# Block ends begun every 12 groups over four accumulator banks, in a split-precision graph layer

**Profiler page.** One profiled execution on the slowest core, in us unless ns is written; L12 is line 12 of the kernel. 1 busy time (PEld: TensorE's weight loads), 2 busy tenths in 40 slices (PEclk: granted clock), 3 DMA queues, 4 the chain that ended last, 5 costly groups with the idle time before them and its releaser, 6 DMA issues.

```text
span 739.5 us, 9862 instructions
## 1 busy us (share of the span) xinstructions
PE 715.9 (97%) x3200; PEld 591.1 (80%) x3200; DVE 648.1 (88%) x601; ACT 552.6 (75%) x440; POOL 42.7 (6%) x20
## 2 busy tenths in 40 slices
PE   4999999999998999999999999999999999999995
PEld 3778888787786888888888888888888888888884
DVE  5989999998888899898999989899898999889894
ACT  5877777786877777787776877777787776877772
POOL 0000000000000010100101010010100101010010
PEclk9999999999999999999999999999999999999998
DMA  9999999999998999999999999999999999999920
GB/s 355 417 419 419 419 418 417 423 421 421 407 389 316 402 376 397 377 384 414 352 404 362 390 404 367 410 357 388 376 375 421 361 393 352 396 405 350 418 110 14
DMA packets 42071, 277.24 MB, mean 375 GB/s; under 512 B 4800, under 2 KB 4928, under 8 KB 9536
## 3 DMA queue, kind: packets, MB, share of 16 engines
q1 hardware_dynamic: 39600, 272.91, 92.6%
q10 hardware_dynamic: 2448, 4.03, 1.4%
HBM read 272.73 MB, written 4.19 MB: 374 GB/s over the span
## 4 chain that ended last, share of the span: by engine, by line
PE 71%; DMA 14%; DVE 7%; ACT 4%; issue 2%; SPq 1%; ACTq 0%; DVEq 0%
PE y_acc L460 70%; DMA adj_raw<-adj_groups 14%; DVE adj_low L315 5%; ACT adj_high L200 3%; PE agg L439 1%; DVE stats L349 1%; ACT x_stage L254 1%; DVE x_stage L340 0%; ACT rows L254 0%; SPq L150 0%; DVE rows L340 0%; DVE mean_gap L357 0%; SPq L165 0%; ACTq L261 0%; DVE factor L384 0%
## 5 line engine op out<-in xcount | busy, mean ns | idle before, releaser
L315 DVE TENSOR_TENSOR adj_low<-adj_raw,adj_high 128x2048 fp32r<-128x2048 f32 (+1 forms) x261 | 580.6, 2252 | 71.0 <-ACT adj_high L200 69.6
L200 ACT ACTIVATE adj_high<-adj_raw 128x2048 fp32r<-128x2048 f32 (+1 forms) x261 | 488.4, 1884 | 139.9 <-PE y_acc L460 106.6
L460 PE MATMUL y_acc<-adj_high,x_high 128*128 128x512 f32 x1024 | 401.7, 392 | 15.3 <-DVE adj_low L315 15.2
L460 PE MATMUL y_acc<-adj_low,x_high 128*128 128x512 f32 x1024 | 399.2, 390 | 0.0
L460 PE MATMUL y_acc<-adj_high,x_low 128*128 128x512 f32 x1024 | 399.0, 390 | 0.0
L460 PEld LDWEIGHTS y_acc<-adj_high,x_high 128*128 128x128 f32 x1024 | 192.6, 188 | 59.1 <-issue 10.7
L460 PEld LDWEIGHTS y_acc<-adj_high,x_low 128*128 128x128 f32 x1024 | 192.6, 188 | 40.2
L460 PEld LDWEIGHTS y_acc<-adj_low,x_high 128*128 128x128 f32 x1024 | 192.7, 188 | 39.0
L507 POOL TENSOR_TENSOR residual<-x_high,x_low 128x512 f32<-128x512 f32 x16 | 42.5, 2657 | 666.0 <-DVE rows L340 300.9
L254 ACT ACTIVATE x_stage<-x_stage,shift,rstd 128x128 f32<-128x128 f32 x30 | 12.4, 484 | 16.4 <-DVE shift L390 16.4
L254 ACT ACTIVATE rows<-rows,shift,rstd 128x128 f32<-128x128 f32 x32 | 13.2, 484 | 12.8 <-DVE shift L390 12.8
(11 more groups left out here) (24 smaller groups left out, 46.7 us busy)
## 6 DMA issues: line engine op xcount, KB each, us to landing
adj_raw<-adj_groups SPq DMA_DIRECT2D x254, 1024.0 KB, 7.8
x_stage<-x_rows SPq DMA_DIRECT2D x16, 256.0 KB, 17.1
adj_raw<-adj_groups SPq DMA_DIRECT2D x4, 512.0 KB, 5.9
out_rows<-rows ACTq DMA_DIRECT2D x8, 256.0 KB, 6.4
out_rows<-x_stage ACTq DMA_DIRECT2D x7, 256.0 KB, 6.3
out_rows<-x_stage SPq DMA_DIRECT2D x1, 256.0 KB, 2.0
weights<-w_agg ACTq DMA_DIRECT2D x1, 64.0 KB, 5.0
gate_logits<-gate_w ACTq DMA_DIRECT2D x1, 32.0 KB, 3.1
```

The source lines that it names most:

```text
L200: nc.scalar.activation(adj_high[:, ring_slot, part], adj_raw[:, slot, part], ACT.Copy).then_inc(high_ready, end - first)
L315: nc.vector.tensor_tensor(adj_low[:, g % RING, part], adj_raw[:, g % SLOTS, part], adj_high[:, g % RING, part].bitcast(F32), ALU.subtract)\
L460: last = nc.tensor.matmul(y_acc[:, bank, :], x_part[:, chunk, :], adj_part[:, g % RING, part], start=(chunk == 0 and n == 0), stop=(chunk ...
```

**Timings so far.**

| what | value |
|---|---|
| time, median of 3 runs | 741.53 us (741.43 to 741.6) |
| the profiled execution's own time | 741.32 us |
| its span | 739.5 us |
| TensorE (PE) busy | 715.9 us (97%), 3200 matmuls |
| VectorE (DVE) busy | 648.1 us (88%) |
| ScalarE (ACT) busy | 552.6 us (75%) |
| GpSimd (POOL) busy | 42.7 us (6%) |
| DMA | 277.24 MB, mean 375 GB/s |
| granted TensorE clock, mean | 0.997 |

**Computes.**

```python
# x: 8192x128 f32, adj: 8192x8192 f32, w: 8192, W_agg: 128x128
agg = relu((adj @ x) @ W_agg)
s = sigmoid(w)[:, None]
y = x + s * agg + (1.0 - s) * x
out = (y - mean(y)) / sqrt(var(y) + 1e-5)      # over each row of 128
```

**Modification.** The ends of all blocks now follow one table, `AT`, which is `ALONE` with 4 taken from every step, counted from the group at which the end begins. The end of block b begins at group max(16(b+1)+4, 50+12b) of the whole run: 50, 62, 74, 86, 98, 110, 122, 134 for blocks 0 to 7, and from block 8 on at group 4 of the next stream, as before. Before, the ends began (copy of y) at groups 52, 56, 68, 72, 84, 100, 116, 132, 148. Blocks 0 to 8 take the four banks of `y_acc` in turn, later ones banks 2 and 3; before, banks 0 and 3 alternated from block 3 on. Streams 3 to 9 are written out, and the loop starts at stream 10 (before: 3 to 5, and 6). The same edits are made on ScalarE, VectorE and TensorE.

```diff
-BANKS = WOVEN + 1
+BANKS = 4
-ALONE = Steps(copy=4, product=4, gate=8, mix=9, stats=10, root=12, invert=13, normalize=14, store=15)
-EARLY = Steps(copy=4, product=4, gate=8, mix=8, stats=8, root=10, invert=10, normalize=11, store=11)
-LATE = Steps(copy=8, product=8, gate=12, mix=12, stats=12, root=14, invert=14, normalize=15, store=15)
+AT = Steps(copy=0, product=0, gate=4, mix=5, stats=6, root=8, invert=9, normalize=10, store=11)
+SPACING = 12
+End = namedtuple("End", "b parity bank begins")
+def end_begins(b):
+    return max(GROUPS * (b + 1) + RING, WOVEN_GROUPS + 2 + SPACING * b)
+STEADY = 10
+def bank_of(b):
+    return b % BANKS if b < STEADY - 1 else 2 + b % 2
+def ends_in(s):
+    return [End(b, b % 2, bank_of(b), end_begins(b) - GROUPS * s) for b in range(BLOCKS)
+            if -AT.store <= end_begins(b) - GROUPS * s < GROUPS]
...
             def stream(s, ending, last=False):      # ScalarE; VectorE likewise
                 for g in range(GROUPS):
-                    for b, parity, bank, at, woven in ending:
-                        if g == at.copy:
+                    for b, parity, bank, begins in ends:
+                        if g == begins + AT.copy:
...
-            stream(3, [(0, 0, 0, EARLY, True), (1, 1, 1, LATE, True)])
-            stream(4, [(2, 0, 2, EARLY, True), (3, 1, 3, LATE, False)])
-            stream(5, [(4, 0, 0, ALONE, False)])
-            with act.Fori(3, BLOCKS // 2 - 1) as pair:
-                stream(2 * pair, [(2 * pair - 1, 1, 3, ALONE, False)])
-                stream(2 * pair + 1, [(2 * pair, 0, 0, ALONE, False)])
+            for s in range(WOVEN, STEADY):
+                stream(s, ends_in(s))
+            with act.Fori(STEADY // 2, BLOCKS // 2 - 1) as pair:
+                stream(2 * pair, [End(2 * pair - 1, 1, 3, RING)])
+                stream(2 * pair + 1, [End(2 * pair, 0, 2, RING)])
...
             def stream(s, bank, ends):              # TensorE
+                if isinstance(s, int):
+                    before = [b for b in range(s) if bank_of(b) == bank]
+                    if before:
+                        pe.wait_ge(y_copied, TILES * (before[-1] + 1))
+                else:
+                    pe.wait_ge(y_copied, TILES * (s - 1))
```

More of the change, by code:

```diff
@@ L40, with groups_until @@
         [(b, g) for b in range(WOVEN, BLOCKS) for g in range(GROUPS)]
-BANKS = WOVEN + 1
+BANKS = 4
 X_SLOTS = 4
 Steps = namedtuple("Steps", "copy product gate mix stats root invert normalize store")
-ALONE = Steps(copy=4, product=4, gate=8, mix=9, stats=10, root=12, invert=13, normalize=14, store=15)
-EARLY = Steps(copy=4, product=4, gate=8, mix=8, stats=8, root=10, invert=10, normalize=11, store=11)
-LATE = Steps(copy=8, product=8, gate=12, mix=12, stats=12, root=14, invert=14, normalize=15, store=15)
+AT = Steps(copy=0, product=0, gate=4, mix=5, stats=6, root=8, invert=9, normalize=10, store=11)
[4 more added lines that the diff above has]
+STEADY = 10
+assert all(end_begins(b) == GROUPS * (b + 1) + RING for b in range(STEADY - 1, BLOCKS))
+assert all(end_begins(b) + AT.store < GROUPS * STEADY for b in range(STEADY - 1))
+def bank_of(b):
+    return b % BANKS if b < STEADY - 1 else 2 + b % 2
+assert all(end_begins(b) < GROUPS * c for c in range(WOVEN, BLOCKS) for b in range(c)
+           if bank_of(b) == bank_of(c))
+def ends_in(s):
+    return [End(b, b % 2, bank_of(b), end_begins(b) - GROUPS * s) for b in range(BLOCKS)
+            if -AT.store <= end_begins(b) - GROUPS * s < GROUPS]
+def groups_until(b):
+    if isinstance(b, int) and b < WOVEN:
+        return WOVEN_GROUPS - WOVEN + b + 1
+    return GROUPS * (b + 1)
 def build(nc, adj_groups, x_rows, gate_w, w_agg, out_rows):
@@ L223, in split_x_high, with copy_y @@
                   .then_inc(x_high_ready, GROUP_CHUNKS)
-            def copy_y(b, bank, first=0, end=TILES, woven=False):
-                act.wait_ge(group_used, WOVEN_GROUPS if woven else GROUPS * (b + 1))
+            def copy_y(b, bank, first=0, end=TILES):
+                act.wait_ge(group_used, groups_until(b))
                 nc.scalar.activation(y_t[:, first:end, :].rearrange("d t p -> d (t p)"),
@@ L262, in store, with stream @@
                    .then_inc(out_stored[parity], 16)
-            def stream(s, ending, last=False):
+            def stream(s, ends, last=False):
                 for g in range(GROUPS):
-                    for b, parity, bank, at, woven in ending:
-                        if g == at.copy:
[L268 to L271, removed]
+                    for b, parity, bank, begins in ends:
+                        if g == begins + AT.copy:
+                            copy_y(b, bank)
+                        if g == begins + AT.gate:
+                            gate_agg(b, parity, has_stored=not isinstance(b, int) or b >= 2)
+                        if g == begins + AT.root:
                             root(b)
-                        if g == at.normalize:
+                        if g == begins + AT.normalize:
                             normalize(b, parity, TILES)
-                        if g == at.store:
+                        if g == begins + AT.store:
                             store(b, parity)
@@ L292, in _ @@
             act.wait_ge(gate_ready, 1)
-            stream(3, [(0, 0, 0, EARLY, True), (1, 1, 1, LATE, True)])
-            stream(4, [(2, 0, 2, EARLY, True), (3, 1, 3, LATE, False)])
-            stream(5, [(4, 0, 0, ALONE, False)])
-            with act.Fori(3, BLOCKS // 2 - 1) as pair:
-                stream(2 * pair, [(2 * pair - 1, 1, 3, ALONE, False)])
-                stream(2 * pair + 1, [(2 * pair, 0, 0, ALONE, False)])
-            stream(LAST - 1, [(LAST - 2, 1, 3, ALONE, False)])
-            stream(LAST, [(LAST - 1, 0, 0, ALONE, False)], last=True)
+            for s in range(WOVEN, STEADY):
[3 more added lines that the diff above has]
+                stream(2 * pair + 1, [End(2 * pair, 0, 2, RING)])
+            stream(LAST - 1, ends_in(LAST - 1))
+            stream(LAST, ends_in(LAST), last=True)
             copy_y(LAST, 3, 0, TILES // 2)
@@ L391, in invert, with stream @@
                                                ALU.mult, ALU.mult).then_inc(rstd_ready, 1)
-            def stream(s, ending, last=False):
+            def stream(s, ends, last=False):
                 for g in range(GROUPS):
-                    for b, parity, at in ending:
-                        if g == at.mix:
+                    for b, parity, _, begins in ends:
+                        if g == begins + AT.mix:
                             mix(b, parity)
-                        if g == at.stats:
+                        if g == begins + AT.stats:
                             moments(b, parity)
-                        if g == at.invert:
+                        if g == begins + AT.invert:
                             invert(b)
@@ L413, in _ @@
             dve.wait_ge(keep_ready, 1)
[L414 to L421, removed]
+            for s in range(WOVEN, STEADY):
+                stream(s, ends_in(s))
+            with dve.Fori(STEADY // 2, BLOCKS // 2 - 1) as pair:
+                stream(2 * pair, [End(2 * pair - 1, 1, 3, RING)])
+                stream(2 * pair + 1, [End(2 * pair, 0, 2, RING)])
+            stream(LAST - 1, ends_in(LAST - 1))
+            stream(LAST, ends_in(LAST), last=True)
             mix(LAST, 1, tile_by_tile=True)
@@ L464, in multiply, with stream @@
                 last.then_inc(group_used, 1)
-            def stream(s, bank, ending):
+            def stream(s, bank, ends):
+                if isinstance(s, int):
[4 more added lines that the diff above has]
+                    pe.wait_ge(y_copied, TILES * (s - 1))
                 for g in range(GROUPS):
-                    for b, at, has_before in ending:
-                        if g == at.product:
-                            end_block(b, has_before)
+                    for b, _, _, begins in ends:
+                        if g == begins + AT.product:
+                            end_block(b, not isinstance(b, int) or b > 0)
                     multiply(s, g, g, bank)
@@ L478, in _ @@
             pe.wait_ge(weights_landed, 16)
[L479 to L489, removed]
+            for s in range(WOVEN, STEADY):
+                stream(s, bank_of(s), ends_in(s))
+            with pe.Fori(STEADY // 2, BLOCKS // 2) as pair:
+                stream(2 * pair, 2, [End(2 * pair - 1, 1, 3, RING)])
+                stream(2 * pair + 1, 3, [End(2 * pair, 0, 2, RING)])
             pe.wait_ge(gated_ready, TILES * LAST)
```

**Estimate beforehand.** TensorE was taken to set the pace from about 240 us, with 6.3 us lost earlier to late splits. With 1.2 us expected to remain, 741.5 - 5.1 = 736.4 us; range 735.0 to 739.3.

**Outcome.** New time over old: 0.9916, so faster.

The changed kernel took 735.33 us (median of 4 runs, 735.05 to 735.47) against 741.49 us (741.43 to 741.6) beside it. The ratio is 0.9916, with a 95% interval of 0.9904 to 0.9929: 6.2 us less. Its profiled execution has a span of 733.6 us, against 739.5.

The account below looks back on a forecast made before the run.

Parts of the forecast that it names:

- TensorE sets the pace from 240 us, and 6.3 us are lost between 155 and 252 us: TensorE, blocks 0 to 4: 32 groups and four products, 90.6 us of work, take 96.98 us; nothing later is lost.
- DMA is not what lacks there: DMA in 160 to 200 us: moves 409 to 420 GB/s, above the steady stage's 384; 325 where slots are not freed.
- Twelve groups give the lead back before the next end: VectorE between ends: an estimated 2 to 3 us free per 12 groups should restore its lead over TensorE.
- 1.2 us of the 6.3 will remain, mostly at the first end, which begins when the lead is thin: After the change: 1.2 us of loss stays, mostly at the first end, begun two groups earlier with little lead over TensorE.
- The splits come late because two packed ends stand in 16 groups: Streams shared by two ends: VectorE and ScalarE carry two packed ends in 16 groups, which delays the splits.
- sum of VectorE's free time: VectorE, steady stage: busy 72.0 of 80 us, so about 4.5 us free per 16 groups, estimated 2 to 3 per 12.
- The way to the other side, where 12 groups are too few and each end costs 1.7 us, to 744 us: Ends 12 groups apart: lead not regained, five more ends behind each other, loss 9 us; chance of slower 0.04.

**Why the prediction was right, and where its reasons were not.**

**The cause, in one place.** The kernel before lost 6.4 us in four stalls of TensorE. After the woven part two ends fell into each of streams 3 and 4, in packed steps: normalizing stood in the group right behind the inversion, with the store in the same group. ScalarE sat up to 3.5 us until the shift came, normalized, waited with the store and split the next group, and VectorE sat 2.0 us for that split. A pair of such ends put VectorE further behind than its lead over TensorE. The change took the loss away by giving each end 12 groups and spread steps; the exchange is still in it, but VectorE sits only 1.4 us, and an end fits in the lead. With the old beginnings (groups 52, 56, 68, 72) and the packed steps of blocks 0 to 3 both put back into the changed kernel the time was 741.59 us, that of the kernel before (ratio 0.9999). With the packed steps alone put back it was 735.42 us, with the beginnings alone 736.54 us. With both put back, and only normalizing and store moved one group later, it was 735.51 us, that of the changed kernel (735.33 us).

**Why it takes both.** The account can be kept from the traces. The lead is the time from the end of VectorE's last split before the mix until TensorE needs it. From the beginning of the mix to the end of a later split, VectorE falls behind by the time that passed, less 2.72 us for each split done in it and 0.89 us where a product falls in. What exceeds the lead is lost.

| kernel | lead, us | stretch, us | splits, products in it | behind, us | loss by the account | measured loss of TensorE |
|---|---|---|---|---|---|---|
| before: a packed pair | 4.6 | 159.61 to 189.81 | 8, 1 | 7.5 | 2.9 | 3.2 |
| packed steps, 12 groups apart (one end) | 4.2 | 154.60 to 169.75 | 4, 0 | 4.3 | 0.1 | 0.4 |
| spread steps, beginnings of before (a pair) | 4.6 | 164.17 to 196.66 | 10, 0 | 5.3 | 0.7 | 1.0 |
| changed kernel (one end) | 3.7 | 158.20 to 176.91 | 6, 0 | 2.4 | none | none |
| packed pair, normalizing a group later | 4.6 | 159.92 to 183.7 | 7, 1 | 3.9 | none | none |

The measured loss is the time that TensorE takes from the first end's product to the next product behind the stretch, less those prices: in the kernel before 47.6 us from group 52 to group 68, where 16 groups and the product between them take 44.4. The account is 0.3 us low wherever something is lost. So there is a margin of 3.7 to 4.6 us, and the loss is what goes beyond it. One packed end just fills it, two overflow it. This is why either part of the change, alone, gains most or all of the 6.2 us, and why the parts don't add up.

**Point by point.**

- *TensorE sets the pace from 240 us, and 6.3 us are lost between 155 and 252 us.* Right, with the sum at 6.4 rather than 6.3 us: the loss was counted from distances between products of known groups, 96.98 us for 90.6 us of work. The four idle gaps that the trace shows come to 4.9 us only. The Trainium skill, in "Trainium Kernel Development and Optimization", Performance Expectations, says that matmul busy time is a bad metric of how close a kernel is to its limit, because matmuls are pipelined. The trace agrees: PE's busy time fell by 0.5 us while 5.9 us went from the span.
- *DMA is not what lacks there.* Right: the changed kernel moved 422 and 420 GB/s in 160 to 200 us, and TensorE waited for no split behind 136.37 us.
- *Twelve groups give the lead back before the next end.* Right: at the mix of the first, second and third end of the changed kernel the lead is 3.7 us each time, and no stall shows at any of the ends that lie 12 groups apart. With 8 groups between the beginnings, 736.43 us were measured: 0.6 us were lost in the fourth end and 0.4 us in the fifth.
- *1.2 us of the 6.3 will remain, mostly at the first end, which begins when the lead is thin.* This is the term that was mis-sized: nothing remained. The lead of the first end is no thinner at the mix than that of the second and third, 3.7 us, and an end takes only 2.4 us of it. The time came out 1.1 us below the forecast for this, inside the range.
- *The splits come late because two packed ends stand in 16 groups.* The place was right, and the loss did need both, packed steps and two ends to a stream. But the prediction took it for too much work, as its sum of VectorE's free time shows (about 4.5 us in 16 groups, 2 to 3 us in 12). The kernel with normalizing one group later does the same work in the same 16 groups at 735.51 us. That work puts VectorE 3.9 us behind, which fits in the lead of 4.6; with the waits it was 7.5 us. So VectorE's waiting, and not the work alone, made the loss. The prediction saw busy shares only; the 3.46 us of ScalarE waiting for a shift, with VectorE's 2.00 us right behind it, were in the trace of before.
- *The way to the other side, where 12 groups are too few and each end costs 1.7 us, to 744 us.* Did not come about, since an end with spread steps costs 2.4 us of lead by the account, less than the lead that it finds. The 1.7 us stood in no row.

**What to carry to other kernels.**

Where two engines that each run in program order hand results back and forth, look for a pair of waits, A for B and right behind it B for A, even if both are busy well under 100%: put one more independent piece of work between the result and its use, in the program of the one that waits. Here one group's distance for normalizing and store was worth as much as the whole change (735.51 us against 735.33). Before spreading work out, keep the account of lead and of what each end takes from it: a loss that begins only beyond a margin makes parts of a change look useless, or all-deciding, depending on what else is there.

**What the runs showed of the hardware.**

GpSimd's sum of the residual and VectorE's split hold each other up, and in these traces whichever started first ran at its own speed. In one run the old beginnings and packed steps were put back and the moments moved one group behind the mix. It took 743.01 us, 1.4 us more than without that move. In its first end the residual begins 0.2 us ahead of the split (GpSimd first, then VectorE of the same kernel):

```profile
160.92 1.29 POOL L548 TENSOR_TENSOR residual<-x_high,x_low 128x512 f32<-128x512 f32 x1 [27.16 <-DVE rows L381]
...
176.88 3.27 POOL L548 TENSOR_TENSOR residual<-x_high,x_low 128x512 f32<-128x512 f32 x1 [14.67 <-DVE x_stage L381]
```

```profile
161.13 3.24 DVE L356 TENSOR_TENSOR adj_low<-adj_raw,adj_high 128x2048 fp32r<-128x2048 f32 x1 [0.28 <-ACT adj_high L242]
...
176.72 2.29 DVE L356 TENSOR_TENSOR adj_low<-adj_raw,adj_high 128x2048 fp32r<-128x2048 f32 x1
```

In the first end the residual takes 1.29 us and the split 3.24 in place of 2.29; in the second the split begins first and keeps its 2.29 us, and the residual takes 3.27. The Trainium skill, in "SBUF — State Buffer", Who interferes with whom, says that a VectorE instruction with two SBUF inputs contends with a GpSimd instruction that reads SBUF, and that issue order decides who blocks; both operations are of that kind, and the trace agrees with 0.95 us on one side and 1.98 on the other. Where the moments were not moved, the residual ran beside the moments and no split was slowed. The split in the first end of each pair is slowed by 0.95 and 0.94 us, while the moments there take 0.3 us less than beside the residual. The difference, some 0.65 us a pair, fits the 1.4 us by which that kernel was slower, but no run took this cost away alone, so it is argued and not shown. In the changed kernel the residual stands behind a split's beginning and takes 3.28 us, which nobody waits for: GpSimd's busy time rose from 42.7 to 50.6 us at no cost.
